# Rebuilding the stage between two expert loops: sums, roots, gates, router logits, scatters and loads

**Profiler page.** How to read it: one execution, slowest core, us unless ns; L and a number is a source line. 1 busy time by engine, 2 the same in 40 slices (tenths; PEclk the granted TensorE clock), 3 DMA queues, 4 the chain that set the end, 5 groups by cost and what they waited for, 6 DMA issues and landing times.

```text
span 330.1 us, 7467 instructions
## 1 busy us (share of the span) xinstructions
PE 273.6 (83%) x2098; PEld 256.5 (78%) x2098; DVE 192.5 (58%) x668; ACT 132.6 (40%) x301; POOL 165.8 (50%) x192
## 2 busy tenths in 40 slices
PE   7889689985679999999997677978974899999800
PEld 6669578984679999999993547978974799999700
DVE  3879876794224434444149998876853256556415
ACT  2643671251234444444304754304213265666500
POOL 4000067527774554554424425188777776757610
PEclk9999979978999999999999795797899599999965
DMA  7799111103343322211090000010134334331158
GB/s 201 161 372 410 71 34 59 41 8 96 106 110 91 89 74 62 72 39 36 1 257 1 0 0 2 1 50 24 58 87 111 94 108 112 101 80 56 32 139 243
DMA packets 35978, 30.45 MB, mean 92 GB/s; under 512 B 5055, under 2 KB 32074, under 8 KB 35938
## 3 DMA queue, kind: packets, MB, share of 16 engines
q1 hardware_dynamic: 30672, 21.16, 22.8%
q0 software_dynamic: 4544, 8.47, 7.7%
q10 hardware_dynamic: 722, 0.34, 0.4%
HBM read 18.31 MB, written 12.55 MB: 93 GB/s over the span
## 4 chain that ended last, share of the span: by engine, by line
PE 48%; DVE 17%; SPq 10%; DMA 9%; issue 8%; ACT 5%; POOL 3%; POOLq 0%; DVEq 0%; ACTq 0%
PE bank L669 19%; PE bank L679 14%; DMA BQ<-expert_out 3%; PE bank L808 2%; PE bank L662 2%; SPq L233 2%; DMA X<-in_x 2%; SPq L234 2%; SPq L225 2%; PE bank L629 2%; POOL slots L304 2%; SPq L228 2%; SPq L250 2%; DVE I L971 1%; DMA XS<-slots 1%
## 5 line engine op out<-in xcount | busy, mean ns | idle before, releaser
L304 POOL DMA_INDIRECT slots<-PBF,SL x64 | 66.5, 1039 | 73.9 <-DVE SL L1012 55.9
L312 POOL DMA_INDIRECT expert_out<-YS,XS x78 | 76.2, 976 | 49.8 <-DVE YS L1117 31.2
L669 PE MATMUL bank<-XT,WS 128*128 128x128 f32 x624 | 85.6, 282 | 1.2 <-ACT XT L404 0.9
L669 PEld LDWEIGHTS bank<-XT,WS 128*128 128x128 f32 x624 | 78.3, 197 | 2.0 <-DVE WS L1111 1.1
L704 PE MATMUL bank<-ONES 128*128 128x128 f32 x492 | 67.3, 304 | 1.0 <-POOL NEGHALF L333 1.0
L704 PEld LDWEIGHTS bank<-ONES 128*128 128x128 f32 x492 | 66.1, 219 | 2.5 <-issue 1.4
L679 PE MATMUL bank<-W,H 128*128 x468 | 66.4, 279 | 0.6 <-DVE H L1123 0.6
L679 PEld LDWEIGHTS bank<-W,H 128*128 128x128 f32 x468 | 59.9, 196 | 0.9 <-issue 0.8
L1111 DVE COPY WS<-W 128x512 f32 x78 | 34.7, 445 | 31.5 <-issue 29.0
L404 ACT ACTIVATE XT<-bank 128x128 f32<-128x128 f32 x78 | 21.4, 274 | 47.3 <-PE bank L662 47.3
L1117 DVE TENSOR_SCALAR YS<-bank,XS 128x128 f32<-128x128 f32 x39 | 13.7, 351 | 36.5 <-PE bank L679 36.5
(11 more groups left out here) (212 smaller groups left out, 322.0 us busy)
## 6 DMA issues: line engine op xcount, KB each, us to landing
W<-in_wpack SPq DMA_DIRECT2D x14, 512.0 KB, 10.2
XS<-slots SPq DMA_DIRECT2D x78, 65.0 KB, 1.9
BQ<-expert_out SPq DMA_DIRECT2D x16, 256.0 KB, 4.8
slots<-PAD SPq DMA_DIRECT2D x32, 65.0 KB, 3.6
expert_out<-YS,XS POOLq DMA_INDIRECT x78, 2.3
X<-in_x SPq DMA_DIRECT2D x4, 256.0 KB, 7.1
slots<-PBF,SL POOLq DMA_INDIRECT x64, 2.4
out<-X SPq DMA_DIRECT2D x4, 256.0 KB, 2.8
```

What stands on the lines that cost most here:

```text
L304: nc.gpsimd.indirect_dma_start(slots_d[l][:, :], bass.IndirectOffsetOnAxis(SL[:, l, t, k:k + 1], 0), PB[:, k, t, :], None, bounds_check=XR ...
L312: nc.gpsimd.indirect_dma_start(ys_d[l][:, :], bass.IndirectOffsetOnAxis(XS[a % NXS][:, CH:CH + 1].bitcast(i32), 0), YS[a % NYS][:, :], Non ...
L669: last = nc.tensor.matmul(bank[2 + a % 3][:, ks], WS[a % 2][:, ks], XT[a % 2][:, :], start=True, stop=True)
```

**Old kernel.**

| what | value |
|---|---|
| three timed runs | 331.51, 329.6, 331.52 us (median 331.51) |
| the profiled execution | 331.88 us, span of its trace 330.1 us |
| TensorE matmul busy | 273.6 us (83%) |
| VectorE busy | 192.5 us (58%) |
| ScalarE busy | 132.6 us (40%) |
| GpSimd busy | 165.8 us (50%) |
| mean granted TensorE clock | 0.921 of full speed |

**Reference program.**

```python
x = x + attention(layernorm(x))              # 2 x 1024 tokens of 128, linear attention, conv, projection
n = layernorm(x); probs = softmax(n @ router_w.T); top 2 of 8, weights renormalized
x = x + sum over the two experts of weight * gelu(n @ w1[e]) @ w2[e]     # hidden 512
n = layernorm(x)
r = sigmoid(n @ Wa + ba);  i = sigmoid(n @ Wx + bx)
at = sigmoid(Lam) * exp(-r * log 8)
bt = sqrt(1 - at * at) * (i * n)
y[t] = at[t] * y[t-1] + bt[t]                 # along each sequence;  x = x + y
n = layernorm(x)
logits = (n * rsqrt(mean(n*n) + 1e-6) * 128**-0.5 * router_scale) @ router_w
top 2 of 8 experts, renormalized softmax weights times per_expert_scale
x = x + sum over the two experts of weight * (gelu(n @ gate0[e]) * (n @ gate1[e])) @ linear_w[e]   # hidden 256
```

**Patch.**

- Results of the experts: destination rows are renumbered so that a group's two results lie together for each partition; one load for each group takes the place of two. TensorE adds X and the two results in PSUM with identity matmuls, ScalarE copies the sum back to X, statistics are taken from PSUM.
- The reciprocal roots of the two layer norms and of the RMS, made by GpSimd with a power, are made by ScalarE's Sqrt and a VectorE reciprocal. The norms' rows are shared between VectorE and ScalarE.
- The gates use Tanh in place of Sigmoid; `at` and `at*at` are two Exp of the gate, each with a bias of its own. The product of gate and input moves from GpSimd to VectorE.
- Router logits are a linear function of the row before it is normalized: a part from the old X (`old_in`) and a part from the recurrence's output (`new_logits`), added; the transposes of the normalized rows are gone.
- Both layers: a batch's 8 first choices are scattered before its 8 second choices (before: alternating by tile), the copy for the second choices is waited for later, and the scatter has no bounds check any more.
- Both layers: the row numbers of the `XS` loads are read into registers in lots (3, 6, then 6 at a time), and the nine early loads are issued ahead of the eight pads, which stood between them before.
- The order of slots and weights in routing is turned round in the second layer. Two activations for `log(sigmoid(Lam))` move to ScalarE's start.

The diff, cut to its core (names `summed`, `old_in`, `turned_in` and others exist once on each engine):

```diff
             sp.wait_ge(s[f"rows_{l}"], 1)
             sp.wait_ge(s[f"scat0_{l}"], 16 * BT * TOP)
-            def load(j):
+            held = [sp.alloc_register(f"row{u}_{l}") for u in range(HELD)]
+            pad = [sp.alloc_register(f"pad{u}_{l}") for u in range(EXPERTS)]
+            def load(j, reg):
                 a = B + j
-                row = sp.value_load(TBL[0:1, l, 0, j:j + 1], min_val=0, max_val=XROWS - P)
+                row = sp.snap(reg, min_val=0, max_val=XROWS - P)
                 if a >= NXS:
                     sp.wait_ge(s[f"yo{(a - NXS) % NYS}"], sent(a - NXS))
                 sp.dma_start(XS[a % NXS][:, :], slots_d[l][bass.ds(row, P), :]).then_inc(s[f"xs{a % NXS}"], 16)
+            def fetch(first, end):
+                sp.load(held[0:end - first], TBL[0:1, l, 0, first:end])
+            def lot(first, end):
+                for j in range(first, end):
+                    load(j, held[j - first])
+            for first, end in LOTS[0:2]:
+                fetch(first, end)
+                lot(first, end)
             sp.wait_ge(s[f"padrow_{l}"], 1)
-            for j in range(3):
-                load(j)
+            sp.load(pad, CNTI[0:1, l, 0, :])
             for e in range(EXPERTS):
-                row = sp.value_load(CNTI[0:1, l, 0, e:e + 1], min_val=e * REG, max_val=e * REG + TOKENS)
+                row = sp.snap(pad[e], min_val=e * REG, max_val=e * REG + TOKENS)
                 sp.dma_start(slots_d[l][bass.ds(row, P), :], PAD[:, :]).then_inc(s[f"pads_{l}"], 16)
-                if e % 2 == 1:
-                    load(3 + e // 2)
-            for j in range(7, EARLY):
-                load(j)
+            fetch(*LOTS[2])
             sp.wait_ge(s[f"scat1_{l}"], 16 * BT * TOP)
             sp.wait_ge(s[f"pads_{l}"], 16 * EXPERTS)
-            for j in range(EARLY, SLOT_TILES):
-                load(j)
+            lot(*LOTS[2])
+            for first, end in LOTS[3:]:
+                fetch(first, end)
+                lot(first, end)
             for a in range(B + SLOT_TILES - NYS, B + SLOT_TILES):
                 sp.wait_ge(s[f"yo{a % NYS}"], sent(a))
             for g in range(GROUPS):
-                for k in range(TOP):
-                    r0 = k * TOKENS + g * GT
-                    sp.dma_start(BQ[:, k, g].rearrange("p (t c) -> p t c", t=TG),
-                                 ys_d[l][r0:r0 + GT, :].rearrange("(t p) c -> p t c", p=P)
-                                 ).then_inc(s[f"yl{g}_{l}"], 16)
...
-        def pool_rstd(pool, l, g):
-            sl = slice(g * TG, (g + 1) * TG)
-            pool.wait_ge(s["ve"], (l - 2) * GROUPS + g + 1)
-            nc.gpsimd.tensor_tensor(RSTD[:, l, sl], VE[:, l, sl], NEGHALF[:, :], ALU.pow
-                                    ).then_inc(s["rstd"], 1)
...
-        def pool_scatter(pool, l, b, tiles):
+        def pool_scatter(pool, l, b):
             pool.wait_ge(s[f"slot_{l}"], b + 1)
             pool.wait_ge(s[f"row_{l}"], b + 1)
-            pool.wait_ge(s[f"copy_{l}"], b + 1)
-            for t in range(b * BT + tiles.start, b * BT + tiles.stop):
-                for k in range(TOP):
+            for k in range(TOP):
+                if k == 1:
+                    pool.wait_ge(s[f"copy_{l}"], b + 1)
+                for t in range(b * BT, (b + 1) * BT):
                     nc.gpsimd.indirect_dma_start(
                         slots_d[l][:, :], bass.IndirectOffsetOnAxis(SL[:, l, t, k:k + 1], 0),
-                        PB[:, k, t, :], None, bounds_check=XROWS - 1, oob_is_err=False
+                        PB[:, k, t, :], None
...
-        def pool_sum(pool, l, g):
-            pool.wait_ge(s[f"yl{g}_{l}"], 16 * TOP)
-            nc.gpsimd.tensor_tensor(Q[:, g], Q[:, g], K[:, g], ALU.add).then_inc(s[f"sum_{l}"], 1)
...
+                g_.iota(PB[:, k, :, CH:CH + 1].rearrange("p (g t) a -> p g (t a)", t=TG).bitcast(i32),
+                        pattern=[[TOP * GT, GROUPS], [1, TG]], base=k * TG, channel_multiplier=TOP * TG
+                        ).then_inc(s["dest"], 1)
+            pool.wait_ge(s["dest"], TOP)
+            pool_scatter(pool, 0, 0)
+            pool_scatter(pool, 0, 1)
             pool_ffn(pool, 0)
-            for b in range(BATCH):
-                pool_sum(pool, 0, b * BG + 1)
-                for g in range(b * BG, (b + 1) * BG):
-                    pool_rstd(pool, 2, g)
...
             def gates(g):
-                act.wait_ge(s["res_0"], g + 1)
+                act.wait_ge(s["lb"], 1)
                 act.wait_ge(s["r_ps"], g + 1)
-                a_.activation(Q[:, g], bank[2 + g % 2][:, :], ACT.Sigmoid,
-                              bias=COLS[:, C_BA:C_BA + 1]).then_inc(s["r"], 1)
+                a_.activation(Q[:, g], r_bank[g][:, :], ACT.Tanh, scale=0.5, bias=HB[:, 0:1]).then_inc(s["r"], 1)
                 act.wait_ge(s["i_ps"], g + 1)
-                a_.activation(K[:, g], bank[4 + g % 2][:, :], ACT.Sigmoid,
-                              bias=COLS[:, C_BX:C_BX + 1]).then_inc(s["i"], 1)
-            def decay(groups):
-                for g in groups:
-                    act.wait_ge(s["r"], g + 1)
-                    a_.activation(Q[:, g], Q[:, g], ACT.Exp, scale=-float(np.log(8.0))).then_inc(s["e"], 1)
-            def scale_in(groups):
-                for g in groups:
-                    act.wait_ge(s["t2"], g + 1)
-                    a_.activation(XN[:, g * TG:(g + 1) * TG], XN[:, g * TG:(g + 1) * TG],
-                                  ACT.Sqrt, scale=-1.0, bias=ONES[:, 0:1]).then_inc(s["sq"], 1)
+                a_.activation(K[:, g], i_bank[g][:, :], ACT.Tanh, scale=0.5, bias=HB[:, 1:2]).then_inc(s["i"], 1)
+            def decay(g):
+                act.wait_ge(s["r"], g + 1)
+                act.wait_ge(s["t3_ps"], g + 1)
+                a_.activation(XN[:, g * TG:(g + 1) * TG], Q[:, g].rearrange("p (t c) -> p t c", t=TG), ACT.Exp,
+                              scale=-LN8, bias=LB[:, 1:2]).then_inc(s["e2"], 1)
+                act.wait_ge(s["e2"], g + 1)
+                a_.activation(Q[:, g], Q[:, g], ACT.Exp, scale=-0.5 * LN8, bias=LB[:, 0:1]).then_inc(s["e"], 1)
+            def scale_in(g):
+                act.wait_ge(s["e2"], g + 1)
+                a_.activation(XN[:, g * TG:(g + 1) * TG], XN[:, g * TG:(g + 1) * TG], ACT.Sqrt, scale=-0.25,
+                              bias=QUART[:, :]).then_inc(s["sq"], 1)
...
+            def residual(g):
+                if g == 0:
+                    pe.wait_ge(s["ys"], SLOT_TILES)
+                    pe.wait_ge(s["x1a"], 3 * BATCH)
+                pe.wait_ge(s[f"yl{g}_0"], 16)
+                mm(bank[g][:, :], IDENT[:, :], X[:, g * TG:(g + 1) * TG, :], start=True, stop=False)
+                mm(bank[g][:, :], IDENT[:, :], K[:, g], start=False, stop=False)
+                mm(bank[g][:, :], IDENT[:, :], Q[:, g], start=False, stop=True).then_inc(s["xr_ps"], 1)
...
+                pe.wait_ge(s["t3"], BG * (b + 1))
+                for t in range(BT):
+                    g = b * BG + t // TG
+                    last = mm(bank[5][:, t * EXPERTS:(t + 1) * EXPERTS], XNT[:, g, t % TG * P:(t % TG + 1) * P],
+                              RWC[:, EXPERTS:], start=True, stop=True)
+                last.then_inc(s["old_ps"], 1)
...
+            def new_logits(g):
+                b, first = g // 2, 1 + (g % 2) * GT
+                if g == 0:
+                    pe.wait_ge(s["t3"], 3)
+                elif g == 2:
+                    pe.wait_ge(s["old"], 2)
+                for t in range(TG):
+                    at = (g % BG * TG + t) * EXPERTS
+                    last = mm(logit_bank[b][:, at:at + EXPERTS], O[:, b, first + t * P:first + (t + 1) * P],
+                              RWC[:, EXPERTS:], start=True, stop=True)
+                last.then_inc(s["new_ps"], 1)
+            for g in range(GROUPS):
+                residual(g)
+            spin(10, bank[7])
             turned_in(0)
             turned_in(1)
             gate_products(0)
             gate_products(1)
+            old_in(0)
             turned_in(2)
             turned_in(3)
-            spin(16, bank[7])
+            pe.wait_ge(s["xr"], GROUPS)
+            spin(20, bank[3])
             scanned(0)
+            new_logits(0)
             scanned(1)
+            new_logits(1)
+            old_in(1)
             gate_products(2)
             gate_products(3)
-            pe.wait_ge(s["r"], GROUPS)
+            pe.wait_ge(s["xc"], 2)
+            spin(12, bank[3])
+            pe_rank(pe, 1, 0)
+            spin(30, bank[3])
+            scanned(2)
+            new_logits(2)
+            scanned(3)
+            new_logits(3)
             pe.wait_ge(s["i"], GROUPS)
-            pe_turn(pe, 1, 0)
-            pe_turn(pe, 1, 1)
-            pe_logits(pe, 1, 0)
-            spin(12, bank[5])
-            pe_rank(pe, 1, 0)
-            spin(18, bank[5])
-            scanned(2)
-            scanned(3)
-            spin(24, bank[5])
```

(174 more changed lines are left out.)

224 lines of the change are left out of this document (88 added, 136 removed).

**After the run.** New time over old: 1.0069, so slower.

The changed kernel is not faster but a little slower: a median of 332.85 us (331.04 to 335.21, 12 runs) beside 330.52 us (329.44 to 334.63, 12 runs) of the kernel before on the same chip, a ratio of 1.0069 with a 95% interval of 1.0044 to 1.0095. The forecast was 312 us. The span of the trace went from 330.1 to 331.4 us.

A forecast was written before the change was run, and what follows sets the result against it. No engine is full between the loops; a chain through all of them sets the time, then GpSimd's scatters bound. Gains of 13 + 2 + 3 = 18 us, somewhat more with shorter scatters, gave 312 us, 80% range 304 to 321.

The forecast's parts named there:

- The transposes start about when they did: Between the loops: longer-packet loads save about 2 us, TensorE's 12 sum matmuls give most back, so transposes start about as before.
- 2 us saved up to the recurrence by fewer table loads and no squaring: Between the loops, before the recurrence ends: fewer function table loads and no VectorE squaring save 2 us.
- Recurrence to routing in 4 us rather than 12: Between the loops, first sequence: linear logits, no transposes or GpSimd roots let routing follow the recurrence after 4 us, not 12.
- Routing to the first scatter in 8.7 us: Second layer, first sequence: unstated assumption that the time from routing to first scatter stays as it was, 8.7 us.
- The scatter's start at 204 us, 9 to 10 us early: Second layer's first scatter: claimed to start near 204 us instead of 213.09, 9 to 10 us earlier.
- Then GpSimd bounds: Second layer: 32 scatters at 1.3 us each end near 246 us, hiding the second sequence's routing, ready near 223.
- Tile 9 before the change at about 263 us: Second loop: estimated old start of tile 9, against near 250 after the change; a gain of 13 us.
- 2 us in the first layer: First layer: loads ahead of pads start early tiles sooner, a gain its scatter limits to 2 us.
- The loads ahead of the pads: Both layers: loads issued ahead of pads start the early tiles sooner; limited to 2 us in the first layer.
- 3 us at the last read-back: End of the kernel: the last read-back in fewer, longer packets saves 3 us.
- The check of the scatter's bounds: Scatters: somewhat more than the summed 18 us gained if the scatter without its check is shorter.
- The way to the other side: Second loop's start: TensorE at low clock, scatters no earlier as the second sequence's routing is delayed; then 334 us.

**Why the prediction was wrong.**

The forecast was 312 us, from 331.5; 332.85 us were measured, 0.7% slower than before (interval 0.4 to 0.95%). The main cause is the order of work in TensorE's queue. In the changed kernel the engine worked off 60 filler matmuls until 174.46 us and 10 more later, while the first group of the first loop's results, which now had to be summed on that engine, was there at 169.17 (issued at 164.66, landed 4.5 us later). With 34 in place of the 60 and the 10 gone, and nothing else touched, the kernel took 326.17 us, 1.4% less than the kernel before and 2.1% less than the changed one. This turns a loss into a gain, but it is only a third of what the forecast was off by; the steps below have the rest.

Step by step:

- **"The transposes start about when they did": this is the step that failed.** The forecast set the sums (12 matmuls, 10.3 us) against a read-back 2 us faster and left out what stood ahead of the sums in the queue. In the kernel before the same filler ended at 173.97 us and the first transposes began at 174.71 (the 176.80 of the forecast is the second group's), when their rows had just been normalized by other engines: it cost nothing. The change moved the sum onto TensorE, where it cannot pass the filler. So the first transposes came at 186.83, 12.1 us later, and the first gate product, which follows the transposes of both groups of the sequence, 10.4 us later (188.12 for 177.74). Of these 10.4, 5.3 are the 60 fillers (174.46 for 169.17) and 2.2 the 10. The read-back was not faster: its first group was complete 1.2 us later than before (169.17 for 167.95). The remaining 1.7 us are the new path from the data to the gate products, 0.7 of it the sums of the other two groups, which stand ahead of the transposes. The Trainium skill, "TensorE: Matmul & The Clock Gate", "Step-by-step: what each phase is for", states that matmuls stay in program order and only weight loads are pulled ahead; this trace agrees, as the sums started right behind the filler, 5.3 us after their data.
- **2 us saved up to the recurrence by fewer table loads and no squaring: about 0.6.** From the first gate product to the end of the first sequence's recurrence it was 14.1 us for 14.7. ScalarE loads two function tables in that stretch in both kernels, and 14 in all for 13.
- **Recurrence to routing in 4 us rather than 12: right.** It took 4.7 us (202.21 to 206.94) for 12.0. The linear logits and the roots on ScalarE do what they were credited with: the recurrence ended 9.8 us late and the logits were only 2.6 us late.
- **Routing to the first scatter in 8.7 us, silently left as it was: wrong by 4.7.** It took 13.4 us, for two reasons. The ranks came 4.7 us behind the counts (214.90 for 210.23) where it was 1.8 before, behind four gate products of the other sequence, three of them at 1.2 GHz, and 12 fillers: again the queue, 2.9 us. The other 1.8 us, from the ranks to the scatter, come from turning round slots and weights. Before, VectorE made the weights while it waited for the ranks; now it waits idle for 4.32 us and makes them behind the slots, from 216.49 to 219.51, with the scatter waiting. In the old order these 3.0 us would fit into the idle time, so I estimate a first scatter about 3 us earlier; this was not run. Moving the ranks ahead of the gate products gave 3.9 us at the first scatter in the trace, 1.7 of it from elsewhere, and 331.91 us in the times: too small a difference for its interval.
- **The scatter's start at 204 us, 9 to 10 us early: it came at 220.31, 7.2 us late.** With the filler cut, the table loads moved and the ranks ahead it starts at 207.44, and the kernel takes 321.64 us, 3.0% under the kernel before, about half of the 5.9% that were forecast. Its span is 9.7 us shorter than before: 3.3 from a first loop that ends earlier, 2.3 from the stage between the loops up to the first scatter (50.2 us for 52.5), 2.4 from scatters with less between them, 2.7 from tile 9 following the last of them sooner, less 1.1 behind it. So the stage that was rebuilt gains 2.3 us at its best, not 9 to 10. The 7.2 us won between recurrence and routing go into a read-back 0.9 us later, 1.4 us more from the data to the end of the recurrence, 0.8 more of waiting for the ranks and 1.8 for the weights behind the slots.
- **"Then GpSimd bounds", at 1.3 us for each scatter: right.** 32 starts span 41.4 us (220.31 to 261.72), and tile 9 of the second loop began 4.4 us after the last one. In the four kernels made from it by reordering the same distance was 4.3 to 4.5 us, and tile 9 to the end 65 to 67 us, so a late first scatter goes straight into the time. The second sequence was not ready near 223 but at 238.84; that cost nothing here, as GpSimd reached it at 242.54, and 2.3 us in the two kernels with the ranks ahead.
- **Tile 9 before the change at about 263 us: it was 266.07.** The estimate took three tiles at full pace behind the seventh; they ran at 1.2 GHz at first (granted clock 0.50 from 258 to 264 us). The base was 3 us in the change's favour. Of the 7.2 us that the first scatter was late, GpSimd's gapless run made up 4.6, and the loads in lots (row numbers read several at a time, the early loads ahead of the pads), with which tile 9 follows the last scatter by 4.4 us and not 7.0, the other 2.6: tile 9 starts at 266.10 now.
- **2 us in the first layer: 0.5 us was lost, since a cost was left out, and the gain was sized too small.** The loads in lots alone, in the kernel before, bring tile 9 of the first loop from 100.70 us to 95.19; in the changed kernel with the table loads moved away it starts at 97.03. But the two activations moved to the start bring two table loads more, 1.28 us each; the first deviation came at 8.16 us for 6.01, TensorE was at 1.2 GHz from 10 to 15 us (granted clock 0.50, for 1.00 before), and the first scatter of the first layer slipped by 3.0 us. With the two put behind the first loop the kernel took 330.95 us for 332.85. The forecast took them for free because they are tiny; what they need is a table. The Trainium skill, "ScalarE: Activation LUTs", "What ACT_TABLE_LOAD costs", gives about 1.28 us for the load, which this trace shows, and 1.38 us of drain behind it, which it does not: from one load to the next it is 1.52 us, with an activation of 0.20 between.
- **The loads ahead of the pads: right, and hidden in the result.** Alone in the kernel before they gave 1.05% (326.92 us), a third of what the best reordered kernel gains in all (half of it by the spans, 5.1 of 9.7 us); with the old loads put back the changed kernel took 337.28 us.
- **3 us at the last read-back: 0.6 us.** From the last result's landing to the end it is 13.0 us for 13.6. On the page one issue of 512 KB lands in 6.3 us where one of 256 KB took 4.8: half as many issues, but the same bytes.
- **The check of the scatter's bounds**, to which the last 1.5 us of the forecast fell (331.5 less 18 is 313.5, not 312), was worth 13 ns for each scatter (1026 for 1039).
- **The way to the other side** was given as 334 us, through a low clock at the start of the second loop and a late second sequence. The time came close to that, and mostly for another reason. TensorE was at 1.2 GHz at tile 0 and again at tile 9, and the scatters did not come earlier, but GpSimd never waited for the second sequence: the first one was late, behind fillers put there to hold the clock, which was at 1.00 through the sums with 60 of them ahead and with 34.

The time after tile 9 is also 1.3 us longer. TensorE waited 4.07 us for tile 9, then ran at 1.2 GHz, and is 1.65 us behind the kernel before at tile 12 (272.08 for 270.43); the read-back gives 0.6 back. Not tried: the weights ahead of the slots again, and fewer fillers ahead of the ranks. The sums of two groups ahead of the transposes and the other two behind them, not tried either, could give 0.7 us by these rows.

**What to carry to other kernels.**

When work moves to another engine, read what that engine has in its queue at the moment the data comes, filler above all: it is sized to the old order of work, looks like a busy engine in every share and like no wait in the chain, and shows itself only as the idle time of those who wait for it. Do in the time of a wait what does not depend on it: the same weights that cost nothing ahead of the slots cost up to 3 us behind them. Price a tiny activation by its table, not by its elements. And where two limits are close (here the start of tile 9 at 266.07, with the paced loads, and the last scatter at 259.07 plus 4.4 us), a change that lifts one shows nothing until the other moves as well: follow one milestone, here the first scatter and tile 9, through both traces.

**What the runs showed of the hardware.**

- GpSimd's scatters to `expert_out` were longer when they started early in VectorE's copy of the weights (0.43 us): 1.06 to 1.20 us when they started 0.08 to 0.21 us behind the copy's start (113 scatters in five of the eight kernels), 0.97 to 1.00 us when they started 0.31 to 0.44 us behind it (311 scatters, in all eight). So it is not the overlap as such, but where the scatter falls in the copy. The windowed timeline, kernel after: the copy at 296.38 for 0.43 us, the scatter 0.15 us behind it.

```profile
296.38 0.43 DVE L1102 COPY WS<-W 128x512 f32 x1 [0.34 <-issue]
...
296.53 1.13 POOL L313 DMA_INDIRECT expert_out<-YS,XS  x1 [0.30 <-issue]
```

  From 277 to 311 us of the kernel after GpSimd so runs at TensorE's 1.45 us for each tile and not at its own 1.29, and does not make up what it is behind; once the copies stop, the last scatters start 1.29 us apart. The Trainium skill, "SBUF — State Buffer", "SBUF: two separate sides", says that VectorE in its two-port modes and GpSimd share a port that one holds for a whole instruction; the rows do not speak against it, and no run here tests it.
- Taking the bounds check off an indirect scatter changed its mean from 1039 to 1026 ns and the pace from 1.27 to 1.26 us: nothing worth having.
